# Adding the shared part to the output by DMA in four more chunks of a scan and mixture-of-experts layer

### What is the reference?

```python
xn = _layernorm(x)
# scan part
u, v = split(xn @ in_proj_w.T + in_proj_b)
delta = softplus(u @ delta_proj_w.T); B = u @ b_proj_w.T + b_proj_b
u_conv = silu(causal_conv(u))
h = exp(delta * A) * h + (delta * u_conv) * B          # 16 states for each of 1024 columns, 2048 steps
y = (h . c_param) * silu(v)
# feed-forward part
shared = swiglu(xn @ w_shared_in) @ w_shared_out
hid = swiglu(xn @ w1_shared)
routed = sum over the top 2 of 8 experts e:  prob_e * (hid @ w2[e])
out = x + y + shared + routed
```

### Which lines change?

`CADD` goes from 5 to 1, so that chunks 1 to 4 take the second way as well. All that is derived from `CADD` follows: which "ou" banks ScalarE and which VectorE empties, the stores of x rows from `xtok`, the wait of a load of `xtok` for the store of the rows that it overwrites, and the slot of that load (`+ 4` in place of `+ 1`). Two waits are mended for it: ScalarE's for an `ost` buffer, and GpSimd's for the stored x rows, which is now for those of its own chunk.

```diff
-CADD = 5
+CADD = 1
...
                         elif kind == "ou":
                             n = 8 * c + 4 * key[2] + key[3]
                             sc.wait_ge(S.pe_ou, n + 1)
-                            nm, val = ost_done(n - R_OST)
-                            sc.wait_ge(SEM[nm], val)
+                            if n >= R_OST:
+                                nm, val = ost_done(n - R_OST)
+                                sc.wait_ge(SEM[nm], val)
                             sc.activation(ost[:, n % R_OST, :], bank(key), AF.Copy).then_inc(S.ac_ou, 1)
...
                             g.wait_ge(S.ac_ou, n + 1 - 8 * CADD)
-                            g.wait_ge(S.s_xst0, 16 * 2 * (NCH - CADD))
-                            g.wait_ge(S.s_xst1, 16 * 2 * (NCH - CADD))
+                            g.wait_ge(S.s_xst0, 16 * 2 * (c + 1 - CADD))
+                            g.wait_ge(S.s_xst1, 16 * 2 * (c + 1 - CADD))
```

### Where does the old version spend its time?

One profiled execution on the slowest core, in us unless ns is written; L12 is line 12 of the kernel. 1 busy time (PEld: TensorE's weight loads), 2 busy tenths in 40 slices (PEclk: granted clock), 3 DMA queues, 4 the chain that ended last, 5 costly groups with the idle time before them and its releaser, 6 DMA issues.

```text
span 2162.7 us, 36854 instructions; the slowest of 8 cores (2132.2 to 2162.7 us)
## 1 busy us (share of the span) xinstructions
PE 1614.0 (75%) x8272; PEld 707.7 (33%) x8410; DVE 1672.0 (77%) x1920; ACT 1209.4 (56%) x2008; POOL 1629.4 (75%) x1499
## 2 busy tenths in 40 slices
PE   3538677897689878988789558868798678856665
PEld 2213323342234333433334123423343233423232
DVE  2288698999989999999999969899797879860000
ACT  3445555567546755675567436666477656652232
POOL 3577687788759886879678747888797979884675
PEclk9759898999899889998999779988999899988797
DMA  8798967776766767555645346657866688756787
GB/s 211 162 166 174 203 157 198 181 182 165 192 181 159 207 178 233 170 173 170 220 133 167 128 149 214 143 149 183 240 164 147 155 209 232 167 85 119 135 121 132
DMA packets 183588, 370.57 MB, mean 171 GB/s; under 512 B 29193, under 2 KB 47753, under 8 KB 182089
## 3 DMA queue, kind: packets, MB, share of 16 engines
q1 hardware_dynamic: 118464, 240.66, 36.7%
q0 software_dynamic: 53008, 113.91, 30.5%
q10 hardware_dynamic: 11904, 13.63, 1.8%
HBM read 438.62 MB, written 119.34 MB: 258 GB/s over the span
## 4 chain that ended last, share of the span: by engine, by line
PE 23%; DMA 22%; issue 20%; DVE 18%; POOL 11%; ACT 4%; DVEq 1%; SPq 1%; POOLq 0%; ACTq 0%
DVE h L1089 11%; DMA out<-xtok,xf 8%; PE pG L1559 7%; POOL dbu L1397 7%; DMA ring<-wsb 5%; PE pG L1650 3%; PE pG L1689 3%; DMA out<-ost 3%; PE pG L1660 3%; DMA wsb<-wst 2%; DMA xtok<-x 2%; ACT pA L906 1%; PE pG L1626 1%; DMA w1s<-w2b,xf 1%; PE pG L1665 1%
## 5 line engine op out<-in xcount | busy, mean ns | idle before, releaser
L1397 POOL TENSOR_TENSOR dbu<-rep,brep 128x512 bf16<-128x512 bf16 x960 | 1118.9, 1217 | 251.6 <-DVE h L1089 234.0
L906 ACT ACTIVATE pA<-rep,acol 128x512 f32<-128x512 bf16 x1024 | 704.0, 690 | 635.2 <-DVE h L1089 608.9
L1089 DVE TENSOR_TENSOR_SCAN h<-pA,state,dbu 128x512 bf16<-128x512 f32 x768 | 946.0, 1265 | 82.3 <-POOL dbu L1397 77.5
L1559 PE MATMUL pG<-xnT,ring 128*128 128x512 bf16 x1536 | 391.2, 404 | 105.4 <-DMA ring<-wsb 69.0
L1689 PE MATMUL pG<-w1s,xn 128*128 128x512 bf16 x1094 | 301.1, 427 | 95.2 <-DMA w1s<-w2b,xf 53.1
L1089 DVE TENSOR_TENSOR_SCAN h<-pA,dbu 128x512 bf16<-128x512 f32 x256 | 302.4, 1207 | 29.8 <-POOL dbu L1397 28.6
L1559 PEld LDWEIGHTS pG<-xnT,ring 128*128 128x128 bf16 x1536 | 149.2, 102 | 306.2 <-issue 169.6
L1552 PE MATMUL pY<-h,csel 128*32 128x512 bf16 x1024 | 108.3, 412 | 183.5 <-DVE h L1089 168.5
L1689 PEld LDWEIGHTS pG<-w1s,xn 128*128 128x128 bf16 x1136 | 115.9, 107 | 256.7 <-issue 168.5
L917 ACT ACTIVATE tt<-pG 128x512 f32<-128x512 f32 x256 | 148.6, 582 | 78.2 <-PE pG L1559 55.6
L1048 ACT ACTIVATE xtok<-pG,xf 128x512 f32<-128x512 f32 x142 | 96.4, 679 | 137.1 <-PE pG L1689 120.0
(11 more groups left out here) (138 smaller groups left out, 1755.6 us busy)
## 6 DMA issues: line engine op xcount, KB each, us to landing
rep<-dud SPq DMA_DIRECT2D x256, 256.0 KB
ring<-wsb SPq DMA_DIRECT2D x256, 256.0 KB
brep<-bd SPq DMA_DIRECT2D x64, 512.0 KB
xtok<-x SPq DMA_DIRECT2D x32, 512.0 KB, 7.5
w2b<-w POOLq DMA_DIRECT2D x32, 512.0 KB
ost<-x SPq DMA_DIRECT2D x40, 256.0 KB
out<-ost SPq DMA_DIRECT2D x40, 256.0 KB, 6.1
dud<-du SPq DMA_DIRECT2D x64, 128.0 KB
```

What stands on the lines that cost most here:

```text
L906: sc.activation(pA[:, k % R_DA, :], rep[:, rr % R_REP, 0, :], AF.Exp, scale=acol[:, col:col + 1]).then_inc(S.s_exp, 1)
L1089: v.tensor_tensor_scan(h[:, k % R_H, :], pA[:, k % R_DA, :], dbu[:, k % R_DB, :], 0.0 if c % 4 == 0 else state[:, si:si + 1], ALU.mult, AL ...
L1397: g.tensor_tensor(dbu[:, k % R_DB, :], rep[:, rr % R_REP, 1, :], brep[:, n % 2, ng, :], ALU.mult).then_inc(S.s_dbu, 1)
L1559: ins = t.matmul(bank, lhs[:, 128 * kc:128 * (kc + 1)], xnT[:, c % 2, :, kc, :], start=(kc == 0), stop=(kc == 7))
```

### What were the times without the change?

| | |
|---|---|
| time, median of 3 runs | 2180.85 us (2150.59 to 2204.26) |
| time of the profiled execution | 2164.28 us |
| its span on the slowest core | 2162.7 us (all cores: 2132.2 to 2162.7) |
| PE busy | 1614.0 us (75%) |
| VectorE (DVE) busy | 1672.0 us (77%) |
| ScalarE (ACT) busy | 1209.4 us (56%) |
| GpSimd (POOL) busy | 1629.4 us (75%) |
| scans on VectorE, line 1089 | 946.0 us (768 of 1265 ns) and 302.4 us (256 of 1207 ns) |

### What did the forecast say?

VectorE was taken to set the pace, busy 91% in 480 to 710 us. Terms: -19 (relief) + 15 (x loads) + 5 (output buffers) = +1 us on 2180.85, so 2182 us, range 2150 to 2216.

### Faster or slower?

New time over old: 1.0099, so slower.

The changed kernel took 2179.11 us (median of 4 runs, 2170.16 to 2185.89); the kernel before, with a fourth run added, 2165.72 us (2147.01 to 2204.26). The ratio is 1.0099, with a 95% interval of 1.0052 to 1.0145: about 21 us slower (11 to 31), within 2%.

The account below looks back on a forecast made before the run.

Parts of the forecast that it names:

- The loads of x: Chunks 1 to 3: VectorE waits 5 us, the store, for each of three late xtok loads, 15 us in all.
- VectorE's relief: Chunks 1 to 4: 32 output combinations of 0.665 us leave VectorE, 21.3 us, of which 19 us reach the end.
- Nine tenths of the removed time reach the end: Of the 21.3 us removed from VectorE in chunks 1 to 4, about nine tenths, 19 us, shorten the kernel.
- Waits for the three output buffers: 32 more ScalarE copies wait for transfers from three output buffers, costing 5 us at VectorE.
- The way to a much slower kernel: Chunks 1 and 2: accumulating transfers queue behind weight copies, each group of four holds scans 10 us; time near 2225 us.

### Why was the prediction right in the verdict and wrong in its terms?

**The outcome and its cause.** The change costs 1.0% (0.5 to 1.5%), about 21 us. The main cause is that x tiles for the norm are asked for too late at the heads of chunks 0, 1 and 2. With those loads three slots later and nothing else changed, the kernel before took 1.0101 of its time, 22 us more. With the new output way, the x rows of chunks 1 to 3 left out and the loads at their old place, so that nothing makes them late, it took 1.0017 (0.9970 to 1.0064); with only the loads put three slots later in that same kernel, 1.0127. The forecast said 2182 us, 2150 to 2216, and within 2%: 2179.11 lies inside. But it stood on +1 us over a time before of 2180.85, and that was a median of three runs; with one more run it is 2165.72. The change to explain is +21, not +1, so the near hit of the time is luck, mostly the scatter of the time before.

**The loads of x: 15 us forecast, 22 to 36 measured.** This is the step that failed. I priced each of three chunk heads at 5 us, the time in which a store lands, and put the move by three slots at nothing beside it. A place in a list of in-order waits has no fixed price. At the head of chunk 0 the three slots put the loads behind a load of converted weights that couldn't be issued before 115 us, so they left at 115.8 us in place of 94.4, VectorE waited 26.8 us in one piece for the statistics, and the first `z` product of chunk 0 (slot 17 of that chunk, a mark of how far a core has come) started at 146.1 us in place of 134.3. With the loads three slots later and nothing else, that mark came at 143.6 us and the kernel took 22 us more (14 to 30); with the loads late, the stores of x rows and the waits for them, but the output still made on VectorE, it took 1.0165, 36 us more (22 to 49). The store would have cost the same: with the loads back at their old place and only the wait for the store kept, a store took 15.6 us there (the median of such stores was 6.5 us in that run, 4.9 in the changed kernel), the first `z` came at 144.8, and the ratio was 1.0106. So at this head the two causes don't add; either alone makes the tile come at 122 to 127 us. The Trainium skill, "DMA: Bandwidth & Descriptors", in "Issuing engines are not separate DMA queues", says that transfers of all issuing engines run on the same 16 DMA engines and interleave. The trace agrees: SyncE's store took those 15.6 us in the stretch in which GpSimd issued eight copies of weights. No run took the copies away, so how much of it is theirs is not shown.

**VectorE's relief: 19 us forecast, no gain clear of noise measured.** 21.3 us of combinations left VectorE. From the first `z` of chunk 1 to the first of chunk 5 (mean of 8 cores) its busy time fell by only 15 us, from 841.8 to 826.8: one small gate instruction took 4.5 us more there. In the same stretch its waits for TensorE's sums at `z` grew from 11.3 to 17.7 us. Three pairs of kernels differ by the output way. With loads late and x rows stored, the new way measured 14 us less (1.0165 against 1.0099), and part of that can be the transfers that only the old way has; with loads late and no stores of x rows in chunks 1 to 3 it measured 6 us more (1.0101 against 1.0127); with loads early it took 1.0017 (0.9970 to 1.0064) of the time before, 4 us more. None of the three is clear of noise, so it is not shown that any of the 19 us came. "Nine tenths of the removed time reach the end" was the second mis-sized term. How much of the missing part goes to the longer instruction, to the `z` waits or to later transfers stays open.

**Waits for the three output buffers.** The forecast put 5 us there. ScalarE waited 7.4 us for them over 56 copies, against 6.1 over 24 before, so the added 32 cost 1.3 us. The way to a much slower kernel that I named, accumulating transfers queueing behind the weight copies, did not happen: their median landing time was 6.3 us.

**What I left out.** I treated the heads as one price each, paid on its own. With the change made from chunk 2 on only, the head of chunk 0 was as before (first `z` at 135.8 us), and yet the scans were 16 us late at chunk 2, since the later heads now waited longer; the ratio was 1.0052. With the x rows copied from memory to memory, in 12 transfers of 512 KB in SyncE's list, the first head was repaired and the time was lost again in chunks 1 to 3. With the copies in the second half of the chunk before, VectorE waited 19.8 us for the stores of `du`, and the ratio was 1.0122; with the copies spread over the start of their own chunk, TensorE waited 87.8 us for weights (69.0 before the change), and it was 1.0077. In none of the places tried did the transfer of the x rows come free.

### What carries over to other kernels?

When a change moves an entry in an engine's list of waits, look at what stands between the old place and the new one, and when that entry could be issued in the trace before: the delay is that entry's, not the number of slots. The latency of a transfer has to be read in the stretch where it will wait: a store of x rows took 15.6 us at the head of chunk 0 where the median over that kernel was 6.5. And before work is taken off the busiest engine, make the version that has only the cost side; here it took 36 us more (22 to 49), against at most 21 to gain.

### What did the runs show of the hardware that was not expected?

A small VectorE instruction with two inputs in SBUF grew by more than ten times when GpSimd worked without a pause beside it. In the changed kernel one of 128x32 elements, `gd<-gl,gm`, whose usual length is 0.17 us, took 2.63 us in chunk 3. VectorE's timeline of the slowest core:

```profile
960.61 1.28 DVE L1090 TENSOR_TENSOR_SCAN h<-pA,state,dbu 128x512 bf16<-128x512 f32 x1
961.80 2.63 DVE L1117 TENSOR_TENSOR gd<-gl,gm 128x32 f32<-128x32 f32 x1
964.35 0.68 DVE L1364 SCALAR_TENSOR_TENSOR s_t<-tt,pG 128x512 bf16<-128x512 f32 x1
```

and GpSimd's:

```profile
958.99 0.87 POOL L1477 DMA_DIRECT2D out<-ost  x1 [0.67 <-ACT ost L1009]
959.59 4.78 POOL L1398 TENSOR_TENSOR dbu<-rep,brep 128x512 bf16<-128x512 bf16 x4
964.03 1.19 POOL L1477 DMA_DIRECT2D out<-ost  x1
```

GpSimd had waited for ScalarE's copy and issued the new transfer, and then made up for it with four products back to back, from 959.59 to 964.37 us; VectorE's instruction ended at 964.43, with the last of them. In the kernel before it took 0.16 us in that chunk, and there GpSimd pauses between its products and makes no such transfers. Core 0, VectorE and then GpSimd:

```profile
931.33 0.16 DVE L1116 TENSOR_TENSOR gd<-gl,gm 128x32 f32<-128x32 f32 x1
```

```profile
929.04 3.67 POOL L1397 TENSOR_TENSOR dbu<-rep,brep 128x512 bf16<-128x512 bf16 x3 [0.62 <-DVE h L1089]
933.43 1.15 POOL L1397 TENSOR_TENSOR dbu<-rep,brep 128x512 bf16<-128x512 bf16 x1 [0.72 <-DVE h L1089]
```

It is no single case: in the changed kernel the instruction took 2.61 to 2.63 us in chunk 3 on all eight cores, and 2.14 to 2.45 us once more in chunk 4. The kernel before has it too, but elsewhere: up to 1.6 us in chunk 0 on five of the eight cores, and never above 0.23 in chunks 1 to 4. The Trainium skill, "GPSIMD Engine Reference", section "Specifications", says that GpSimd's interfaces to SBUF are shared with VectorE, and that there is contention with VectorE instructions that have two inputs in SBUF; the trace agrees, with 2.63 us in place of 0.17. The time falls on the engine that sets the pace here. From the first `z` of chunk 1 to the first of chunk 5 this instruction took 5.5 us in place of 1.0, which is most of why 21.3 us of removed work left VectorE only 15 us less busy.
